# Cross attention: two heads share a score tile, probes are packed into wider reductions

## The diff under test

- Of the four products of query and key parts three are kept, so one head's stack has 48 rows (49 with the row of maxima) instead of 64. Two heads stand in one stack, one from partition 0, the other from partition 64.
- A score tile now holds one key chunk for two heads, instead of two key chunks for one head.
- Probes cover the keys in pieces of 512 and 236; the 236 of two query chunks stand in one bank and are reduced by one instruction. There are 36 reductions in a unit, six in a step, instead of 48. They run two steps further ahead.
- In a step both groups of sums stand together, after two scores and two probes; one probe, two scores and three probes follow.
- The transposes of maxima and of outputs go through the score tiles and are copied out by ScalarE; the division is a multiplication on GpSimd, which also adds the result.
- Queries and keys are loaded in twelve DMAs instead of eight, and nothing is padded with zeros.

```diff
-        q_stack = [sb(f"q_stack{k}", [P, GH, PAD], F32R) for k in range(SLOTS)]
-        k_stack = [sb(f"k_stack{k}", [P, GH, PAD], F32R) for k in range(SLOTS)]
+        q_stack = [sb(f"q_stack{k}", [P, PAIRS, PAD], F32R) for k in range(SLOTS)]
+        k_stack = [sb(f"k_stack{k}", [P, PAIRS, T], F32R) for k in range(SLOTS)]
...
-        probs = sb("probs", [P, 2, GH, 2, HALF])
-        part_max = sb("part_max", [P, GH, TILES, 2])
+        probs = sb("probs", [P, 2, 2, GH, HALF])
+        part_max = sb("part_max", [P, 2, PAIRS, TILES, 2])
...
+        PAIRS = GH // 2
+        LOWER = P // 2
+        MAX_ROW = 3 * DH
+        WIDE_KEYS = 512
+        TAIL = T - WIDE_KEYS
+        SHARE = 6
+        PROBES = SHARE * STEPS
+        EARLY = 2
...
+        def probe_of(i):
+            group, kind = divmod(i, 3)
+            j, rest = divmod(group, 2 * (TILES // 2))
+            return (j, *divmod(rest, 2), kind)
+        def probes_in(u, s):
+            ahead, chunk = (1, s + EARLY) if s < STEPS - EARLY else (2, s - (STEPS - EARLY))
+            if not before(u, UNITS - ahead):
+                return []
+            return [(ahead, chunk * SHARE + k, ring_at(u, s, k)) for k in range(SHARE)]
...
             @block.gpsimd
+                for u in range(UNITS):
+                    pool.wait_ge(inverted, u + 1)
+                    pool.tensor_tensor(o_rows[:, :, :, :], o_raw[:, :, :, 0:DH],
+                                       inverse[:, :, :, :].broadcast_to([P, TILES, GH, DH]), ALU.mult
+                                       ).then_inc(divided, 1)
...
             @block.sync
-                    for stack, dram, parts in [(q_stack, q_parts, (0, 1, 0, 1)), (k_stack, k_parts, (0, 1, 1, 0))]:
+                    for stack, dram, parts in [(q_stack, q_parts, (0, 0, 1)), (k_stack, k_parts, (0, 1, 0))]:
...
             @block.tensor
-                        last = pe.matmul(ring[bank][0:ROWS[c], 0:HALF],
-                                         q_stack[its_slot][0:MAX_ROW, head, c * P:c * P + ROWS[c]],
-                                         k_stack[its_slot][0:MAX_ROW, head, HALVES[half]], start=True, stop=True)
+                    rows = slice(k * LOWER, k * LOWER + MAX_ROW)
+                    for c, keys, at_col in ([(2 * pair, slice(WIDE_KEYS, T), 0), (2 * pair + 1, slice(WIDE_KEYS, T), TAIL)]
+                                            if kind == 2 else [(2 * pair + kind, slice(0, WIDE_KEYS), 0)]):
+                        last = pe.matmul(ring[i % RING][0:ROWS[c], at_col:at_col + keys.stop - keys.start],
+                                         q_stack[its_slot][rows, j, c * P:c * P + ROWS[c]],
+                                         k_stack[its_slot][rows, j, keys], start=True, stop=True)
                     last.then_inc(filled, 1)
...
-                    for m in range(2):
-                        c = 2 * pair + m
-                        last = pe.matmul(score[e % 2][:, m, 0:HALF], k_stack[slot][:, head, c * P:(c + 1) * P],
-                                         q_stack[slot][:, head, HALVES[half]], start=True, stop=True)
-                    last.then_inc(score_done, 1)
+                    c = 2 * pair + m
+                    claim(at)
+                    for k in range(2):
+                        rows = slice(k * LOWER, k * LOWER + MAX_ROW + 1)
+                        last = pe.matmul(score[tile][0:ROWS[c], k, 0:HALF], k_stack[slot][rows, j, c * P:c * P + ROWS[c]],
+                                         q_stack[slot][rows, j, HALVES[half]], start=True, stop=True)
+                    last.then_inc(tile_filled, 1)
...
-                        score_one(u, slot, s, 0)
+                        for item in range(2):
+                            score_two(u, slot, s, item)
                         some(2)
-                        score_one(u, slot, s, 1)
+                        sums(0)
+                        sums(1)
                         some(1)
-                        sums(0)
-                        some(2)
-                        score_one(u, slot, s, 2)
-                        some(1)
-                        score_one(u, slot, s, 3)
-                        some(1)
-                        sums(1)
-                        some(len(todo))
+                        if s == 4 and before(u, UNITS - 1):
+                            turn_max(u + 1, *spot(u, "max"))
+                        for item in range(2, GH):
+                            score_two(u, slot, s, item)
+                        some(SHARE)
+                        if s == 2 and at_least(u, 1):
+                            turn_out(u - 1, *spot(u, "out"))
...
             @block.vector
-                        dve.tensor_reduce(part_max[0:ROWS[c], head, c, half:half + 1], ring[bank][0:ROWS[c], 0:HALF],
-                                          AX.X, ALU.max).then_inc(used, 1)
+                    if kind == 2:
+                        dve.tensor_reduce(part_max[:, k, j, 2 * pair:2 * pair + 2, 1],
+                                          ring[i % RING][:, 0:2 * TAIL].rearrange("p (c n) -> p c n", c=2),
+                                          AX.X, ALU.max).then_inc(used, 1)
                     else:
+                        c = 2 * pair + kind
+                        dve.tensor_reduce(part_max[0:ROWS[c], k, j, c, 0:1], ring[i % RING][0:ROWS[c], :],
+                                          AX.X, ALU.max).then_inc(used, 1)
...
             @block.scalar
-                            act.activation(probs[:, s % 2, head, :, :], score[e % 2][:, :, 0:HALF], ACT.Exp
-                                           ).then_inc(prob_done, 1)
+                        act.activation(probs[0:n, s % 2, m, 2 * j:2 * j + 2, :], score[tile][0:n, :, 0:HALF], ACT.Exp
+                                       ).then_inc(tile_used, 1)
```

More of the change, by code:

```diff
@@ L620, in cross_attention @@
         v_loaded = [sem(f"v_loaded{k}") for k in range(SLOTS)]
-        ones_placed = [sem(f"ones_placed{k}") for k in range(SLOTS)]
-        row_loaded, padded, q_padded, ones_made, zeroed = (
-            sem("row_loaded"), sem("padded"), sem("q_padded"), sem("ones_made"), sem("zeroed"))
+        ones_made, ones_placed, zeroed, padded = sem("ones_made"), sem("ones_placed"), sem("zeroed"), sem("o_padded")
         filled, used = sem("ring_filled"), sem("ring_used")
-        negated, rows_ready = sem("negated"), sem("rows_ready")
@@ L626, in cross_attention @@
[L626 to L639, removed]
+        negated, row_loaded = sem("negated"), sem("row_loaded")
@@ L640, in plan, with tiles_of @@
+        tile_filled, tile_used, pv_done = sem("tile_filled"), sem("tile_used"), sem("pv_done")
+        o_copied, inverted, divided, added = sem("o_copied"), sem("inverted"), sem("divided"), sem("added")
+        QK_LOADS, ROW_LOADS = 12, 2
+        def tiles_of(u):
             out = []
             for s in range(STEPS):
-                items = probes(1, s + 1) if s < STEPS - 1 else probes(2, 0)
-                if s in (2, 3) and at_least(u, 1):
-                    items.append(("out", -1, s - 2))
@@ L645, in plan @@
-                if s == STEPS - 1 and before(u, UNITS - 1):
-                    items.insert(min(len(items), 2), ("max", 1, 0))
-                out.append(items)
-            return out
[L649 to L652, removed]
+                for k in range(GH):
+                    out.append(("exp", s, k))
+                    if s == 4 and k == 1 and before(u, UNITS - 1):
+                        out.append(("max", s, k))
@@ L653, in cross_attention @@
+                if s == 2 and at_least(u, 1):
+                    out.append(("out", s, GH))
+            return out
+        PER_UNIT = len(tiles_of(1))
+        first_tile = [1]
         for u in range(UNITS):
[L654 to L659, removed]
-            if isinstance(u, int):
-                return firsts[u] + at, (firsts[u] + at) % RING
-            at += firsts[1] - PER_UNIT
-            return u * PER_UNIT + at, at % RING
+            first_tile.append(first_tile[-1] + len(tiles_of(u)))
@@ new lines, in cross_attention, with spot @@
+        assert PER_UNIT % 2 == 0 and all(first_tile[u] == u * PER_UNIT for u in range(1, UNITS))
+        OUT_LAST = first_tile[UNITS]
+        def spot(u, kind, s=0, k=0):
+            names = [t if t[0] == "exp" else t[:1] for t in tiles_of(u)]
+            at = names.index(("exp", s, k) if kind == "exp" else (kind,))
+            if isinstance(u, int):
+                return first_tile[u] + at, (first_tile[u] + at) % 2
+            return u * PER_UNIT + at, at % 2
+        def probe_of(i):
+            group, kind = divmod(i, 3)
+            j, rest = divmod(group, 2 * (TILES // 2))
+            return (j, *divmod(rest, 2), kind)
@@ L665, in cross_attention, with ring_at @@
+        def ring_at(u, s, k):
+            return u * PROBES + ((STEPS + EARLY) * SHARE + s * SHARE + k)
+        def probes_in(u, s):
[3 more added lines that the diff above has]
```

(136 more changed lines are left out.)

103 lines of the change are left out of this document (28 added, 75 removed).

## The program it belongs to

```python
k = jnp.concatenate([k[halfB:], k[:halfB]], axis=0)
v = jnp.concatenate([v[halfB:], v[:halfB]], axis=0)
scores = jnp.einsum('bnhd,bmhd->bhnm', q, k) / jnp.sqrt(jnp.float32(C))
prob = jax.nn.softmax(scores, axis=-1)
out = jnp.einsum('bhnm,bmhd->bndh', prob, v).reshape(B, N, C)
...
h = h + attention(layernorm(h))
```

## Baseline

| | |
|---|---|
| time, median of 3 runs | 3178.01 us (3174.44 to 3179.87) |
| time of the profiled execution | 3176.22 us |
| span of the profiled execution | 3174.2 us, 56235 instructions |
| PE (TensorE matmul) busy | 2804.6 us (88%) |
| PEld (TensorE weight load) busy | 2239.2 us (71%) |
| DVE (VectorE) busy | 2356.4 us (74%) |
| ACT (ScalarE) busy | 1909.5 us (60%) |
| POOL (GpSimd) busy | 1035.0 us (33%) |
| mean granted TensorE clock | 0.944 |

### One profiled run, no edit

How to read it: one execution, slowest core, us unless ns; L and a number is a source line. 1 busy time by engine, 2 the same in 40 slices (tenths; PEclk the granted TensorE clock), 3 DMA queues, 4 the chain that set the end, 5 groups by cost and what they waited for, 6 DMA issues and landing times. The chain is left out here.

```text
span 3174.2 us, 56235 instructions
## 1 busy us (share of the span) xinstructions
PE 2804.6 (88%) x16922; PEld 2239.2 (71%) x16922; DVE 2356.4 (74%) x4299; ACT 1909.5 (60%) x3200; POOL 1035.0 (33%) x901
## 2 busy tenths in 40 slices
PE   8975999999999999477999999788874988899994
PEld 8975566666665666266999999778873767688883
DVE  4544888888888888585999999767766555578776
ACT  3344366666666666456888888644453666577773
POOL 0033000000000000144555555433332666466664
PEclk9988799999999999777999999899987999899997
DMA  1138543444434433033222222240001111377757
GB/s 52 34 124 289 73 61 51 66 57 54 66 52 59 65 49 42 27 115 120 90 85 86 83 87 87 82 154 0 0 1 67 43 42 44 103 244 244 240 191 232
DMA packets 148350, 290.48 MB, mean 92 GB/s; under 512 B 21966, under 2 KB 76941, under 8 KB 141308
## 3 DMA queue, kind: packets, MB, share of 16 engines
q1 hardware_dynamic: 134652, 264.13, 33.3%
q0 software_dynamic: 13568, 24.75, 2.3%
HBM read 203.15 MB, written 87.11 MB: 91 GB/s over the span
## 5 line engine op out<-in xcount | busy, mean ns | idle before, releaser
L843 DVE TENSOR_REDUCE part_max<-to_dve 128x1 f32<-128x374 f32 (+1 forms) x1536 | 744.3, 541 | 164.0 <-PE to_dve L753 148.3
L905 ACT ACTIVATE probs<-score 128x748 f32<-128x748 f32 x768 | 579.8, 794 | 404.7 <-PE score L773 403.2
L753 PE MATMUL to_dve<-k_stack,q_stack 127*128 127x374 f32 (+1 forms) x1536 | 509.3, 377 | 32.0 <-DMA k_stack<-k_parts 31.9
L753 PEld LDWEIGHTS to_dve<-k_stack,q_stack 127*128 127x128 f32 (+1 forms) x1536 | 272.3, 189 | 300.7 <-DVE part_max L843 252.4
L2608 DVE TENSOR_TENSOR m_hid_lo<-m_hid,m_hid_hi 128x512 fp32r<-128x512 f32 x408 | 288.6, 708 | 190.8 <-ACT m_hid_hi L2581 133.0
L773 PE MATMUL score<-q_stack,k_stack 128*128 128x374 f32 x1536 | 394.8, 339 | 0.0
L1383 DVE TENSOR_TENSOR f_hid_lo_c<-f_hid_c,f_hid_hi_c 128x748 fp32r<-128x748 f32 x256 | 348.5, 1371 | 43.1 <-ACT f_hid_hi_c L1366 40.9
L683 POOL TENSOR_TENSOR h<-h,o_rows 128x256 f32 (+2 forms) x96 | 49.6, 532 | 945.9 <-DVE o_rows L866 945.9
L1279 POOL TENSOR_TENSOR f_acc_c<-f_acc_c,f_gate_c 128x748 f32<-128x748 f32 x112 | 253.6, 2264 | 258.8 <-DVE f_gate_c L1399 258.6
L789 PE MATMUL o_sum<-probs,v_sb 128*17 128x374 f32 (+1 forms) x3072 | 315.8, 483 | 16.4 <-ACT o_cols L896 14.0
L1361 ACT ACTIVATE f_hid_c<-f_up_c,c_b 128x374 f32<-128x374 f32 x512 | 269.2, 572 | 75.4 <-DVE f_hid_lo_c L1383 51.7
(11 more groups left out here) (425 smaller groups left out, 6202.6 us busy)
## 6 DMA issues: line engine op xcount, KB each, us to landing
m_weights<-e_records SPq DMA_DIRECT2D x54, 1028.0 KB
f_gate_c<-c_gates SPq DMA_DIRECT2D x128, 374.0 KB, 3.4
q_stack<-q_parts SPq DMA_DIRECT2D x128, 187.0 KB, 5.4
k_stack<-k_parts SPq DMA_DIRECT2D x128, 187.0 KB, 9.2
e_slots<-blank SPq DMA_DIRECT2D x54, 260.0 KB, 3.7
m_row_in<-e_slots SPq DMA_DIRECT2D x54, 260.0 KB
m_weights<-e_sums SPq DMA_DIRECT2D x16, 640.0 KB
e_records<-l_parts SPq DMA_DIRECT2D x16, 512.0 KB, 3.8
```

Source lines behind the costliest of these rows:

```text
L753: last = pe.matmul(ring[bank][0:ROWS[c], 0:HALF], q_stack[its_slot][0:MAX_ROW, head, c * P:c * P + ROWS[c]], k_stack[its_slot][0:MAX_ROW, ...
L843: dve.tensor_reduce(part_max[0:ROWS[c], head, c, half:half + 1], ring[bank][0:ROWS[c], 0:HALF], AX.X, ALU.max).then_inc(used, 1)
L905: act.activation(probs[:, s % 2, head, :, :], score[e % 2][:, :, 0:HALF], ACT.Exp).then_inc(prob_done, 1)
```

## On the chip

Run time went up by 0.64%.

The changed kernel takes 3197.98 us (median of 10 runs, 3185.43 to 3209.31), the kernel before 3178.08 us (10 runs). The ratio is 1.0064, 95% interval 1.0047 to 1.0081: slower by 0.6%, where 3.4% faster was forecast.

A forecast was written before the change was run, and what follows sets the result against it. VectorE was to bound the attention loop: 24.5 us plus about 2 us of waits, 26.5 us a unit. Saving 3.6 us in some 29 units (104 us) and some 5 at the start gave 3069 us, range 3020 to 3130.

The forecast's parts named there:

- 26.5 us in the forecast: Attention loop, one unit: VectorE's 24.5 us plus about 2 us of waits, against 30.1 us before.
- Grouping the sums adds no wait, since three probes are ahead of them: Attention loop, order of a step: placing both groups of sums together was to cost no wait.
- The clock: a term that was missing: Attention loop, TensorE's granted clock: the prediction names no change of it and gives no size.
- If the two stream at once: Attention loop, paired heads: scores fall from 8.2 to about 4.1 us a unit; if not, 28.5 to 29 a unit, 3140 us.
- twelve groups of sums at 0.82 us: Attention loop, TensorE per unit: 12 groups of sums, put at 9.4 us together.
- the example of streaming at once: Attention loop: eight sums in different columns stream at once, as two heads in different halves might; no size given.
- TensorE was put at about 23 us a unit: Attention loop: TensorE falls from about 27 us a unit to about 23 if paired heads stream at once.
- VectorE, 24.5 us, becomes the bound, with about 2 us of waits: Attention loop, per unit: 36 reductions take 24.1 us, output scaling leaves VectorE; with waits 26.5 us.
- the forecast's rate an element: VectorE's probe reductions in the attention loop: 1.04 ns an element, from 48 elements in 203 ns and 374 in 541.
- The start, 5 us: Kernel start: doing without padding saves some 5 us more.
- The way it might end slower: Attention loop: banks' pace, scores and sums add up to 5.3 us a step, 3220 us; chance of slower 0.06.

## Review

### Why the prediction was wrong

**The main cause, outright.** The loop has 32 units (a unit is one sequence and four heads), each of six steps. The packing does shorten the work of a unit: with the old order of a step put back, a packed unit took 25.65 us where the clock was full, against 30.1 us before and 26.5 us in the forecast. Two things give it all back in the changed kernel. The new order of a step costs 2.97 us (28.62 us a unit at full clock). And TensorE's granted clock, at 2.4 GHz through nearly the whole loop before, is at 1.2 GHz for 18% of it after (0.91 on average), which costs another 2.2 us: the 28 middle units take 30.85 us on average, against 30.09 us before. That is 21.4 us more for these units. The first and the last ones add 7.8 us, and the start is 7.7 us earlier, so that the loop ends 21.5 us later; the spans of the two kernels differ by 20.1 us.

**"Grouping the sums adds no wait, since three probes are ahead of them": wrong.** This is the step by which the forecast put the new order at nothing. Three probes (the scores from which VectorE finds the maxima) were taken to keep VectorE busy, and ScalarE was not looked at. While both groups of sums run, no score is made for ScalarE; it idles 1.44 us in one step at full clock, the next scores wait for its tiles with TensorE empty, and the sums wait behind those. In the unit of 28.62 us TensorE's weight loads wait 3.7 us for ScalarE's exponentials; in the packed unit with the old order (25.65 us) none does. In the old kernel the new order alone costs 122 us (3296.55 against 3174.68 us), with the clock at 1.00.

**The clock: a term that was missing.** The prediction put the loss of clock at nothing and gave no reason; that is its other failed step, 2.2 us a unit. The loss came with the packing and not with the order: with the new order alone in the old kernel TensorE was busy for 815 of 900 us, less than in any other run, and kept 1.00; with the packing and the old order it was busy for 876 of 900 us and had 0.52. That last kernel took 3472.57 us, for a packed unit at 1.2 GHz takes 42.23 us. So of the two orders the one that waits is by far the faster for the packed kernel, because it keeps more of the clock.

Time occupied does not explain it, then. What the runs point to is the number of rows that the matmuls use. Before, probes used 127 rows (half of them zeros) and scores 128; after, 48 and 49. With probes of 112 rows in the changed kernel the clock was 1.00 in every unit of the middle, and the kernel took 3186.78 us. With nothing changed in the old kernel but probes of 64 rows instead of 127, the clock stayed at 0.50, at which every kernel enters the loop, for ten units (in the shortest of four runs, 3686.11 us; the median is 3840.98 us), where the old kernel had it up within 2 us of the first exponential. But it then rose and stayed at 1.00 for the last 20 units with the same matmuls. So fewer rows can keep the clock from rising; that they alone make it fall is not shown. The probes of 112 rows also end the overlap of a probe with a score in the other half of the rows, and that run does not separate the two. Two extra matmuls of 48 rows in the wait did not help (0.93 against 0.92, 3201.22 us), and scores that stream one head at a time, 49 rows instead of two times 49 at once, made it worse (0.83, 3315.46 us).

The Trainium skill ("TensorE: Matmul & The Clock Gate", Part 1: The HAM clock gate) says that the gate follows how busy the engine has been. The runs here agree only if busy is not read as time occupied: the packed kernel with the busier TensorE (876 of 900 us) had the lower clock (0.52).

**"If the two stream at once": right.** The forecast left open whether two heads in different halves of the rows overlap. Their matmuls start 3 ns apart and take 0.44 us together; before, two scores started 0.17 us apart. Two readings beside it were loose and change nothing: twelve groups of sums at 0.82 us are 9.8 us and not 9.4, and the eight matmuls of such a group, taken as the example of streaming at once, start four at a time. TensorE was put at about 23 us a unit and is busy for 23.93 us in the packed unit at full clock and in the old order. The Trainium skill ("TensorEngine Tiling (Array Packing)", Key Properties) has it that different tiles work in parallel, and that a change of tiling mode drains the engine. The traces fit both: the two heads run together, and in the old kernel with probes of 64 rows 0.37 us passed from a probe to a score of 128 rows, against 0.17 us between matmuls of one form.

**"VectorE, 24.5 us, becomes the bound, with about 2 us of waits": right in the sizes of its work, wrong as the bound.** The wide reductions (512 and 472 elements) took 684 and 645 ns, the forecast's rate an element gives 684 and 643. VectorE is busy for 22.5 us a unit, as they overlap a little, so in a unit of 28.62 us it waits 6 us and not 2; for the reductions of 472 elements alone it waits 59.9 us out of 300 for TensorE. In the old order at full clock (25.65 us) it comes nearer to being the bound, but TensorE is busy for 23.93 us there and the two wait for each other.

**The start, 5 us: about right.** The loop begins 7.7 us earlier.

**The way it might end slower** was named as six probes through the three banks that TensorE shares with VectorE holding the scores back, 3220 us. That 3197.98 us lies near it is luck: scores are held back, but by ScalarE's tiles behind the grouped sums, and without the loss of clock a unit would still have been shorter than before (28.62 against 30.1 us).

What stays open: why the grouped order has a clock of 0.91 in the loop and the interleaved one, with the same matmuls, 0.54; why the packed kernels lose the clock again after it has risen, and the old kernel with probes of 64 rows does not; and what lets it rise. No run was made for these.

### What to carry to other kernels

A matmul that uses fewer rows is not a free saving: where a packing takes the contraction from 127 rows to 48, look at the granted clock of the stretch, not at the busy share, and keep in mind that padding with zeros, as the old kernel had it, may be what lets the clock rise. Be wary of mixing matmuls of half and full rows in an interleaved order, as each change cost about 0.2 us here. And when matmuls are grouped that feed no other engine, as the sums here, ask which engine gets nothing to do meanwhile, since its next hand-off is where the time is lost.

### What the runs showed of the hardware that was not expected

- The granted clock can stay at 1.2 GHz for more than 700 us on end with TensorE busy 97% of the time (packed matmuls in the old order: at 1.2 GHz from before the loop, which begins at 341 us, until 1116 us, and 0.52 from 400 to 1300 us); with the kernel before it was up within 2 us of the loop's first exponential.
- Rows of zeros count: the old kernel's probes read 63 rows of zeros, and without them the clock of the loop's first ten units was 0.50 instead of 1.00.
- The same matmuls can run at either clock for long: with probes of 64 rows in the old kernel it was 0.50 for ten units and then 1.00 for twenty (65.0 and 37.5 us a unit).
- A change between matmuls of 64 and of 128 rows, or of 49 and 112, costs about 0.2 us (0.37 us from start to start of matmuls of 374 columns, instead of 0.17). In the kernel before with 64-row probes this made a unit at full clock 37.5 us instead of 30.1.
- Two matmuls in the two halves of the rows start 3 ns apart and end together, in the trace's records at 880.648 and 880.651 us.
